# A three-layer graph attention block: the last layer's sums as three products of rounded halves, and a new sequence on ScalarE and VectorE

**Trace summary.** The page is one execution under the profiler, slowest core; times in us unless marked ns, Lnnn a source line. Parts: engine busy times, 40 slices in busy tenths (PEclk is TensorE's granted clock), DMA queues, the critical chain, the costliest instruction groups (busy, mean ns, idle before and its releaser), DMA issues.

```text
span 897.7 us, 17091 instructions
## 1 busy us (share of the span) xinstructions
PE 850.7 (95%) x6371; PEld 797.1 (89%) x6371; DVE 669.5 (75%) x1797; ACT 501.4 (56%) x1138; POOL 362.0 (40%) x375
## 2 busy tenths in 40 slices
PE   7979989999999999999999999999999999999887
PEld 7878879999989999998998999899899999989875
DVE  5847778787777887777788778778777877868633
ACT  4444646556565655647564665665556566553633
POOL 1652325443434534434443443544344354423230
PEclk9999999999999999999999999999999999999999
DMA  6010101011111101111100111100111110000001
GB/s 217 24 48 26 47 24 48 11 38 48 48 48 48 48 1 49 47 48 49 47 27 22 47 48 49 48 30 24 44 48 49 47 48 25 1 1 25 1 24 47
DMA packets 26832, 36.34 MB, mean 40 GB/s; under 512 B 880, under 2 KB 18176, under 8 KB 26752
## 3 DMA queue, kind: packets, MB, share of 16 engines
q1 hardware_dynamic: 26752, 35.27, 11.8%
HBM read 26.88 MB, written 8.39 MB: 39 GB/s over the span
## 4 chain that ended last, share of the span: by engine, by line
PE 78%; DVE 14%; ACT 4%; issue 2%; POOL 0%; DMA 0%; DVEq 0%; ACTq 0%
PE sums L1097 31%; PE proj L1063 24%; PE sums L1136 12%; DVE prob L773 6%; PE rows L1080 4%; DVE hn L937 3%; PE turn L1114 2%; DVE z L789 2%; PE turn L1049 2%; PE turn L1170 2%; ACT whole L445 1%; ACT xl L436 1%; DVE elu L800 1%; ACT low_row L543 1%; PE rows L1072 1%
## 5 line engine op out<-in xcount | busy, mean ns | idle before, releaser
L1097 PE MATMUL sums<-y,prob 128*128 128x129 f32 x2048 | 253.8, 279 | 4.4 <-DVE prob L773 2.9
L1097 PEld LDWEIGHTS sums<-y,prob 128*128 128x128 f32 x2048 | 241.2, 193 | 12.6 <-DVE prob L773 6.4
L773 DVE SCALAR_TENSOR_TENSOR prob<-rows,r,mask 128x512 f32<-128x512 f32 x320 | 220.2, 745 | 29.6 <-PE rows L1080 29.6
L1063 PE MATMUL proj<-w,hT 128*128 128x264 f32 (+2 forms) x1152 | 157.2, 290 | 17.2 <-ACT xl L436 13.5
L1063 PEld LDWEIGHTS proj<-w,hT 128*128 128x128 f32 x1152 | 143.5, 189 | 26.1 <-ACT xl L436 22.6
L375 POOL TENSOR_TENSOR hT<-whole,hT 128x512 fp32r<-128x512 f32 x62 | 78.1, 1282 | 177.3 <-ACT hT L451 177.3
L436 ACT COPY xl<-proj 128x258 f32<-128x258 f32 (+2 forms) x256 | 92.6, 374 | 80.5 <-PE proj L1063 80.0
L1136 PE MATMUL sums<-xl,prob 128*128 128x256 f32 x512 | 118.0, 379 | 1.3 <-DVE prob L818 1.1
L1097 PE MATMUL sums<-xl,prob 128*128 128x257 f32 x512 | 116.4, 380 | 1.2 <-ACT xl L588 1.2
L375 POOL TENSOR_TENSOR h2T<-whole,h2T 128x512 fp32r<-128x512 f32 x64 | 82.4, 1287 | 81.7 <-ACT h2T L451 81.7
L1097 PEld LDWEIGHTS sums<-xl,prob 128*128 128x128 f32 x512 | 94.6, 190 | 14.1 <-ACT o L488 1.6
(11 more groups left out here) (104 smaller groups left out, 1068.0 us busy)
## 6 DMA issues: line engine op xcount, KB each, us to landing
adj_in<-in_adj SPq DMA_DIRECT2D x16, 1024.0 KB, 5.2
x_in<-in_x SPq DMA_DIRECT2D x16, 512.0 KB, 3.8
out_x<-o SPq DMA_DIRECT2D x15, 512.0 KB, 3.0
prob<-in_L_gnn_W SPq DMA_DIRECT2D x1, 512.0 KB, 4.7
xl<-in_L_gnn_W SPq DMA_DIRECT2D x1, 512.0 KB, 7.3
out_x<-prob SPq DMA_DIRECT2D x2, 256.0 KB, 2.2
xl<-in_L_gnn_W SPq DMA_DIRECT2D x1, 256.0 KB, 7.5
bias<-in_L_gnn_b SPq DMA_DIRECT2D x1, 256.0 KB, 7.3
```

The source lines that it names most:

```text
L773: nc.vector.scalar_tensor_tensor(out=into[:, c, :], in0=rows_b[k][:], scalar=sc.r[:, c, i:i + 1], in1=mask[b.slot][:, c, :], op0=ALU.max, ...
L1063: last = nc.tensor.matmul(proj_b[b][:, 0:n], parts[a][:, k, c * P:(c + 1) * P], w[v][k], start=(k == 0 and a == 0 and v == 0), stop=(k == ...
L1097: last = nc.tensor.matmul(sums_b[k][:, j * n:(j + 1) * n], weight[:, c, d * P:(d + 1) * P], y(c), start=(c == 0), stop=(c == NC - 1))
```

**Old kernel.**

- median of 3 runs: 902.83 us (902.78 to 903.8)
- the profiled execution's own time: 899.5 us
- its span: 897.7 us
- busy TensorE matmul / weight load: 850.7 / 797.1 us
- busy VectorE / ScalarE / GpSimd: 669.5 / 501.4 / 362.0 us
- chain that ended last: TensorE, VectorE, ScalarE: 78%, 14%, 4% of the span
- in that chain, layer 3's sums (L1136): 12% of the span

**Computes.**

```python
h = relu(layernorm(x));  x = x + gat2(elu(gat1(h, adj)), adj)
h = relu(layernorm(x))
Wh = h @ W                                  # [16, 512, 256]
e = leaky(Wh @ a1 [:, :, None] + Wh @ a2 [:, None, :])
e = where(adj > 0, e, -9e15)
attention = softmax(e, axis=1)              # [16, 512, 512]
x = x + leaky(einsum('bij,bjf->bif', attention, Wh))
```

**Patch.** Layer 3's sums of graphs 0 to 14 are made as three products of halves (weights hi·y hi, hi·y lo, lo·y hi) with float32r operands; the last graph keeps float32. The halves of a graph are made in the second half of its tail step: ScalarE copies the weights to their rounded form (4 x 128x512) and writes the scaled features rounded, VectorE makes the remainder of the features (4 x 128x256, `lesser3`), GpSimd the remainder of the weights (4 x 128x512, `lesser3`). To make room in SBUF, `prob3`, `xl3` and `hn` get one buffer instead of two, and elu is written over `ez`.

The sequence changes as well. ScalarE empties the first projection bank of a step ahead of the rounding of the previous step's last elu, and takes `low_row` after three projection chunks instead of two. On VectorE the weights of head 2 are spread between the outputs of layer 2, and the second half of the weights of head 3 is made ahead of the elu of head 1 and the first output of head 2. In the last two steps the sums of layer 3 stand elsewhere, and the last graph's sums go by chunk of sources, not by chunk of targets.

```diff
 ScalarE
+            def hi3(s, c):
+                act.wait_ge(prob_full[2], s.tail.n * NC + (c + 1))
+                nc.scalar.copy(prob3_hi[:, c, :], prob3[:, c, :]).then_inc(hi3_made, 1)
+            def halves3(s):
+                for c in range(NC):
+                    hi3(s, c)
+                for c in range(NC):
+                    scale3(s, c)
...
-                    proj1(s, 0)
+                    from_proj(s, "proj1", 0, xl1[:, 0, GROUP1[0]])
+                if s.back:
+                    turned_hi(Step(s.t - 1), "elu3", 0, h2T, 3)
+                if s.front:
+                    from_proj(s, "proj1", 1, xl1[:, 0, GROUP1[1]])
                     proj1(s, 1)
+                    proj1(s, 2)
                 if s.tail:
...
-                    nc.scalar.activation(low_row[:], rows_b[b][:], ACT.Copy, scale=SLOPE).then_inc(low_row_made, 1)
-                if s.front:
-                    proj1(s, 2)
+                    nc.scalar.activation(low_row, rows_b[b][:], ACT.Copy, scale=SLOPE).then_inc(low_row_made, 1)
+                if s.front:
+                    proj1(s, 3)
                 if s.tail:
                     exps3(s, 0)
-                if s.front:
-                    proj1(s, 3)
...
-                if s.tail and not s.last:
-                    for c in range(NC):
-                        scale3(s, c)
...
                 if s.front:
                     elu_exp(0, SUMS.use(s, "head0", 1)[0])
+                if s.front and s.tail:
+                    halves3(s)
...
                 if s.front:
-                    elu_turned(s, 3)
+                    turned_whole(s, "elu3", 0, ACT.Identity, minus_one[:])
 GpSimd
+            def lesser3(s, c):
+                pool.wait_ge(hi3_made, s.tail.n * NC + (c + 1))
+                nc.gpsimd.tensor_tensor(prob3_lo[:, c, :], prob3[:, c, :], prob3_hi[:, c, :].bitcast(F32), ALU.subtract
+                                        ).then_inc(lo3_made, 1)
...
+                if s.tail and not s.last:
+                    for c in range(NC):
+                        lesser3(s, c)
                 if s.after and s.front:
                     for c in range(KC):
                         lesser(s, "hn1", c, norm1.T, c)
 VectorE
+            def lesser3(s, c):
+                dve.wait_ge(y3_made, s.tail.n * NC + (c + 1))
+                nc.vector.scalar_tensor_tensor(out=y3_lo[:, c, :], in0=xl3[:, c, 0:DIM], scalar=rz3[:, c:c + 1],
+                                               in1=y3_hi[:, c, :].bitcast(F32), op0=ALU.mult, op1=ALU.subtract
+                                               ).then_inc(y3_lo_made, 1)
...
                     head_out(0, 1, SUMS.use(s, "head0", 1))
+                    head_weights(s, 2, range(0, 1))
                 if s.back:
                     layer_out(s, 0)
+                if s.front and s.back:
+                    head_weights(s, 2, range(1, 3))
+                if s.back:
                     layer_out(s, 1)
...
                 if s.front and s.back:
+                    head_weights(s, 2, range(3, 4))
                     elu_out(s, s.front, 0)
-                    head_weights(s, 2, range(0, 2))
                 if s.back:
                     layer_out(s, 2)
...
-                if s.front and s.back:
-                    head_weights(s, 2, range(2, 4))
                 if s.back:
                     layer_out(s, 3)
                     for c in range(NC) if s.front else range(NC - 2, NC):
                         half_moments_x1(s, c)
+                if s.tail and not s.last:
+                    for c in range(NC):
+                        lesser3(s, c)
                 if s.front and s.back:
                     head_out(1, 0, SUMS.use(s, "head1", 0))
...
                 if s.front and s.back:
+                    head_weights(s, 3, range(2, 4))
                     elu_out(s, s.front, 1)
                     head_out(2, 0, SUMS.use(s, "head2", 0))
-                    head_weights(s, 3, range(2, 4))
                     head_out(2, 1, SUMS.use(s, "head2", 1))
 TensorE
-            def sum3(b, d):
+            def sum3(b, a, p):
...
+                        weight, y = ((prob3_hi, y3_hi), (prob3_hi, y3_lo), (prob3_lo, y3_hi))[p]
+                        last = nc.tensor.matmul(sums_b[k][:, j * DIM:(j + 1) * DIM], weight[:, c, d * P:(d + 1) * P],
+                                                y[:, c, :], start=(p == 0 and j == 0 and c == 0),
+                                                stop=(p == 2 and j == 1 and c == NC - 1))
...
-                if s.late:
-                    sum3(s.late, 0)
+                if s.late and s.t != BATCHES:
+                    sum3(s.late, 0, 0)
                 if s.back:
                     peaks(s, s.back, "2", 1, sc2)
-                if s.late:
-                    sum3(s.late, 1)
-                    sum3(s.late, 2)
+                if s.late and s.t != BATCHES:
+                    sum3(s.late, 1, 0)
+                    sum3(s.late, 0, 1)
+                    sum3(s.late, 1, 1)
+                    sum3(s.late, 0, 2)
+                if s.t == BATCHES:
+                    sum3(s.late, 1, 0)
+                    sum3(s.late, 1, 1)
                 if s.back:
                     spread_row(s, "q2", sc2.q, q_made[1], s.back.n + 1)
                 if s.late:
-                    sum3(s.late, 3)
+                    sum3(s.late, 1, 2)
                 if s.last:
...
+                    for p in range(3):
+                        sum3(graph(BATCHES - 2), 1, p)
+                    keep_busy(4)
+                    last_sum3(s.tail)
```

More of the change, by code:

```diff
@@ L169, in gat_block, with __init__ @@
         class Norm:
-            def __init__(self, name):
+            def __init__(self, name, out):
                 self.halves = sb(f"halves_{name}", [P, NC, 6])
@@ L176, in __init__ @@
                 self.shift = sb(f"shift_{name}", [P, NC])
-                self.out = sb(f"hn_{name}", [P, NC, DIM])
+                self.out = out
                 self.T = [sb(f"hT_{name}_{i}", [P, KC, NODES], F32R) for i in range(2)]
-        norm1, norm2 = Norm("1"), Norm("2")
+        hn = sb("hn", [P, NC, DIM])
+        norm1, norm2 = Norm("1", hn), Norm("2", hn)
         class Scores:
@@ L197, in gat_block @@
         xl2 = sb("xl2", [P, NC, DIM + 2])
-        xl3 = [sb(f"xl3_{s}", [P, NC, DIM + 2]) for s in range(2)]
+        xl3 = sb("xl3", [P, NC, DIM + 2])
+        y3_hi = sb("y3_hi", [P, NC, DIM], F32R)
+        y3_lo = sb("y3_lo", [P, NC, DIM], F32R)
         prob1 = [sb(f"prob1_{s}", [P, NC, NODES]) for s in range(2)]
         prob2 = sb("prob2", [P, NC, NODES])
-        prob3 = [sb(f"prob3_{s}", [P, NC, NODES]) for s in range(2)]
+        prob3 = sb("prob3", [P, NC, NODES])
+        prob3_hi = sb("prob3_hi", [P, NC, NODES], F32R)
+        prob3_lo = sb("prob3_lo", [P, NC, NODES], F32R)
         rz1 = sb("rz1", [P, 2 * HEADS, 2])
@@ L204, in gat_block @@
         ez = [sb(f"ez_{s}", [P, NC, HEAD_DIM]) for s in range(2)]
-        elu = [sb(f"elu_{s}", [P, NC, HEAD_DIM]) for s in range(2)]
         h2T = [sb(f"h2T_{i}", [P, HEADS, NODES], F32R) for i in range(2)]
@@ L208, in gat_block @@
         rz2 = sb("rz2", [P, NC])
-        low_row = sb("low_row", [P, NODES])
+        low_row = prob2[:, 0, :]
         low_col = sb("low_col", [P, NC])
@@ L217, in gat_block @@
                                                           ].rearrange("p (k f) -> p k f", k=KC)
-        w2_whole, w3_whole = xl2[:], xl3[0][:, 0:KC, :]
+        w2_whole, w3_whole = xl2[:], xl3[:, 0:KC, :]
         att_rows = sb("att_rows", [16, P])
@@ L223, in gat_block @@
         att3 = att[:, 2 * HEADS + 4:16].rearrange("p (t k) -> p k t", t=2)
-        w1_turned, w2_turned, w3_turned = prob3[0][:, 0:2, :], prob3[0][:, 2:4, :], prob3[0][:, 0, :]
+        w1_turned, w2_turned, w3_turned = prob3[:, 0:2, :], prob3[:, 2:4, :], prob3[:, 0, :]
         turn_b = [bank(f"turn{i}") for i in range(2)]
@@ L276, in gat_block @@
         y2_made = sem("y2_made")
-        y3_made = sem("y3_made")
+        y3_made, y3_lo_made = sem("y3_made"), sem("y3_lo_made")
+        hi3_made, lo3_made = sem("hi3_made"), sem("lo3_made")
         ez_made = sem("ez_made")
@@ L503, in exps3 @@
                 act.wait_ge(expo_made, s.tail.n * NC + (c + 1))
-                nc.scalar.activation(prob3[s.tail.slot][:, c, :], prob3[s.tail.slot][:, c, :], ACT.Exp, scale=keep[:, c:c + 1]).then_inc(e3_made, 1)
+                nc.scalar.activation(prob3[:, c, :], prob3[:, c, :], ACT.Exp, scale=keep[:, c:c + 1]).then_inc(e3_made, 1)
             def scale3(s, c):
                 act.wait_ge(rz3_made, s.tail.n * NC + (c + 1))
-                y3 = xl3[s.tail.slot][:, c, 0:DIM]
-                nc.scalar.activation(y3, y3, ACT.Copy, scale=rz3[:, c:c + 1]).then_inc(y3_made, 1)
+                y3 = xl3[:, c, 0:DIM] if s.last else y3_hi[:, c, :]
+                nc.scalar.activation(y3, xl3[:, c, 0:DIM], ACT.Copy, scale=rz3[:, c:c + 1]).then_inc(y3_made, 1)
```

(83 more changed lines are left out.)

**Effect.** Run time went up by 2.1%.

The changed kernel takes 922.86 us (median of 4 runs, 920.85 to 923.78) against 902.81 us before; the ratio is 1.0209, with a 95% interval of 1.0187 to 1.0231. So it is slower, clear of noise; whether by 2% or more, the interval leaves open. The profiled execution took 922.35 us, its span is 920.6 us. Busy times are 842.7 us for TensorE's matmuls, 716.9 for VectorE, 541.9 for ScalarE, 440.5 for GpSimd.

A forecast was written before the change was run, and what follows sets the result against it. The prediction took TensorE to bound a middle step of 53 us. Its terms, 17 + 17 + 3 - 6 = 31 us less, gave 872 us; it forecast 873 us, 8 times in 10 between 861 and 889.

The forecast's parts named there:

- The sums: Layer 3's sums on TensorE: 5.8 us a step as float32r products instead of 6.9, some 17 us over 15 graphs.
- ScalarE's new sequence: Head of a step: three quarters of TensorE's 22.6 us wait for ScalarE to empty projection banks saved, 17 us.
- VectorE's remainders: Ahead of head 1's output, 0.35 us spare: four add 1.6 to 1.9 us; head 2's moved weights make most room.
- GpSimd's own extra work: GpSimd's 4 x 1.25 = 5 us a step falls into idle stretches and costs nothing.
- The order around head 3: Head 3's first sums wait for head 2's output, behind two weights and an elu; 0.4 us a step charged, 6 us.
- The last steps: End of the kernel: sums by source chunk and cheaper sums save some 3 us.

**Why the prediction was wrong.**

The prediction said that the kernel would get 30 us faster, and it got 20 us slower. The main cause: VectorE's four new instructions that make the remainder of the features run at the same time as two subtractions of GpSimd, and two of the four wait each until a subtraction has ended. They take 3.48 us a step in the place of 1.67 us, on the path. With GpSimd made to wait for them, and no other edit, all 60 took 0.476 to 0.485 us, a step fell from 53.9 to 52.1 us, and the kernel took 895.84 us: 27 us less than the changed kernel, and 0.9929 of the time before (0.9902 to 0.9955). A second, smaller cause is VectorE's new order around head 3: with the old order put back alone a step took 53.2 us, 0.7 us less.

- **The sums: right.** The prediction took 48 rounded products at 0.121 us, 5.8 us a step, in place of 6.9 us. They took 0.120 us each, 5.7 us a step.
- **ScalarE's new sequence: the mechanism right, the term too large.** It said that the waits for a projection bank would go, and the idle time of the weight loads that stood behind it fell from 23.6 to 1.5 us. But TensorE, now earlier, waits at the head of the step for VectorE instead: in the changed kernel 0.56 us before the transposes of the peaks of layer 1 and 0.16 us before those of layer 2. The first half of a step became 1.7 us shorter, against some 2.3 us in the sum (1.1 from the sums, 17 us over 14 steps from the sequence).
- **VectorE's remainders: the step that failed.** The prediction priced the four at 1.6 to 1.9 us from an instruction of the same shape that reads PSUM, and took the room for them from VectorE's idle time and from weights moved into gaps. Undisturbed they cost 1.67 us, so the price was right, and the room was just enough: TensorE then waits for nothing before head 2's sums. What the prediction left out is the company: GpSimd's subtractions of the halves of the next graph's features began 12.9 us after head 0's sums before the change and began 12.9 us after them with it, and the remainders were put exactly there. The trace of the kernel before showed the risk. VectorE's elu, which has two inputs in SBUF, took 0.68 us when alone and 1.32 us beside such a subtraction of GpSimd. Its normalisation took 1.69 us for two instructions in a middle step and 0.73 us for two near the end, where no such subtraction ran. The instruction that the price was taken from (`xb<-sums`, last line) reads one input from PSUM, and all its 64 took the same time:

```profile
L800 DVE SCALAR_TENSOR_TENSOR elu<-ez,z x64: 676/690/1333, 34.9 to 838.2; 128x512 f32<-128x512 f32 x64
L937 DVE TENSOR_SCALAR hn<-xb,stats,rstd x32: 399/410/1475, 88.5 to 868.6; 128x256 f32<-128x256 f32 x32
L811 DVE SCALAR_TENSOR_TENSOR xb<-sums,rz,xb x64: 483/484/486, 76.5 to 865.3; 128x256 f32<-128x256 f32 x64
```

- **GpSimd's own extra work: right that it costs nothing by itself.** Its four new subtractions end before its old ones are due. They do collide with VectorE's elu of head 0, which took 1.09 us in the place of 0.68 us, but VectorE still waited 0.34 us for TensorE after it. It was the old subtractions that collided on the path.
- **The order around head 3: the mechanism right, the term too small.** VectorE now makes two weights of head 3 and an elu ahead of head 2's first output, and head 3's sums wait for the bank that this output frees. The prediction charged 0.4 us for this and the remainders together. With the old order put back alone the kernel took 909.18 us and a step 0.7 us less. With the remainders moved away instead, TensorE still waited 1.21 us before head 3's sums. With both the wait on GpSimd and the old order a step took 52.5 us against 52.1 us with the wait alone, which looks like the contrary; but there the elu of head 1 ran beside GpSimd and took 1.76 us in the place of 0.69 us. What the old order is worth without that collision was not measured.
- **The last steps: open.** The prediction took 3 us off for them. From the last making of the mask to the end the changed kernel took 114.6 us, against 113.5 us before, with a stretch of 3.41 us at half the granted clock that the run before did not have. So this term can't be judged.
- **What the collision does not explain.** Without it the kernel still stays 22.8 us above the forecast of 873 us. Per step, 0.6 us of it are the gain at the head of the step that VectorE took back. The second half of a step takes 29.9 us against 29.0 before, where 0.4 us had been charged: TensorE waits 0.75 us for head 2's output and 0.44 us for the normalised features, and the wait that was put on GpSimd has a part in both, for GpSimd then delivers later what the normalisation needs. That makes 0.6 + 0.5 us a step, or 15 us over 14 steps. Most of the rest lies in the last steps: from the last making of the mask to the end that run took 116.9 us against 113.5 us before, where 3 us less had been forecast, with 10.2 us at half the granted clock. Why the clock fell there stays open.

How the 22.9 us between the two profiled spans add up: 14 middle steps at 1.0 us are 14 us. Two of these steps took 55.6 us, each with a stretch of 3.41 us at half the granted clock: 3.4 us. The time up to the second mask is 4.4 us longer, with 10.2 us at half clock there that the profiled execution before did not have; since that execution took 899.5 us and the median before is 902.8 us, this part may well not be the change's; no run settles it. From the last mask to the end it is 1.1 us.

The Trainium skill has a rule for this: its page "SBUF — State Buffer", section "SBUF: two separate sides", says that VectorE and GpSimd share a pair of ports that is locked for a whole instruction, that a VectorE instruction with two SBUF inputs takes the lock against a GpSimd instruction that reads SBUF, and that the loser blocks. By that rule the remainders had to collide where they were put, and the trace agrees: with two SBUF inputs they took 1.28 and 1.49 us beside GpSimd and 0.48 us without. That the wait is a lock, and not another form of contention, is taken from the page; the runs show only that each blocked remainder ended 0.28 us after GpSimd's subtraction, whether it took 1.28 or 1.49 us.

The moving of the remainders to a later place alone (905.03 us) did not do as well as the wait. It gave ScalarE a new wait of 0.55 us a step, one of the four remainders ran beside GpSimd again (1.28 us), and 1.21 us were left before head 3's sums, where VectorE's new order had stayed.

**What to carry to other kernels.**

An instruction of VectorE that reads two SBUF operands has to be priced with what GpSimd does at that moment, not from its shape; here the normalisation, with one such tensor, was held up as well. Look in the trace for instructions of VectorE whose longest time is twice or three times their median, and at what runs beside them. When an engine has little to spare, a collision can be cheaper to remove from the other side: here a wait on GpSimd, which had idle time, gave back 27 us, and moving VectorE's work gave back 18 us. A change of order can make a new collision, as the old order did when it was put back together with the wait; so two costs that were measured one by one can be added only after a look at what now runs side by side. A gain on TensorE is only as large as the slack of the engine behind it; count what that engine has left after the gain.

**What the runs showed of the hardware that was not expected.**

From the end of GpSimd's subtraction to the end of a VectorE instruction that was held up, the time is the same each time. The remainders (256 elements in each partition) ended 0.28 us after it, the elu (512 elements) 0.55 us, the normalisation (256 elements, one tensor input) 0.15 us, whatever their whole time was (0.73 to 1.77 us for the elu). VectorE's `xb<-sums`, of the remainders' shape but with one input in PSUM, took 0.482 to 0.486 us in the changed kernel, although 45 of its 64 had an instruction of GpSimd beside them.

A very small instruction can be hit as well: VectorE's `rel` of layer 3, 128x4, takes 0.229 us at its shortest and 1.171 us in the median of the changed kernel (0.845 us before the change). In the step shown it ran from 487.69 to 488.86 us, and a subtraction of GpSimd from 487.55 to 488.83 us. GpSimd pays too: the second subtraction beside the remainders took 1.46 us where the first took 1.28.

The granted clock of TensorE fell to its lower level (1.2 GHz) for 3.41 us in two of the changed kernel's 14 middle steps. The fall in the step shown begins at 476.08 us, after TensorE had been idle for 1.06 and 1.61 us in the 8 us before; the other steps have the same two waits and no fall. Such a step took 55.6 us in the place of 53.9. The profiled executions of the kernels with shorter waits showed no such fall between 130 and 860 us.
